# Three triangle layers on one core: the centring of the last group is placed behind the third projection, in another PSUM bank

## The edit

For groups 0 to 6 nothing changes. The four centring matmuls of group 7 are issued by TensorE behind the projection of set 2, and write bank 0 in place of bank 7. ScalarE's copy and square of group 7 stand behind the gates of set 2; they stood between the gates of set 0 and those of set 1. Set 2 waits for seven squares in place of eight, and the transposes of z groups 2 and later, the first of which take bank 0, wait for all eight. No arithmetic is added or removed.

```diff
--- before.py
+++ after.py
@@ -191,6 +191,10 @@
 
             return bank(g % 2)
 
+        def centre_bank(g):
+
+            return g % LAST
+
         def set_bank(t):
 
             return 2 + 2 * (t % 3)
@@ -506,15 +510,17 @@
                 for g in range(DIRECT):
                     act.wait_ge(s["centred"], g + 1)
                     act.activation(group(square, g), ps[:, g, :], ACT.Square).then_inc(s["squared"], 1)
-                centre_and_square(DIRECT, GROUPS - 1)
+                centre_and_square(DIRECT, LAST)
                 gate(0)
-                centre_and_square(GROUPS - 1, GROUPS)
                 if n == 0:
                     act.wait_ge(params_loaded[2], 16)
                     unfold(1)
                 gate(1)
                 keep_z(1)
                 gate(2)
+                act.wait_ge(s["centred"], GROUPS)
+                act.activation(group(centred, LAST), bank(centre_bank(LAST)), ACT.Copy)
+                act.activation(group(square, LAST), bank(centre_bank(LAST)), ACT.Square).then_inc(s["squared"], 1)
                 gate(3)
                 for g in range(1, GROUPS):
                     gate(SPS * g)
@@ -931,7 +937,8 @@
                     keep_busy(4, 2)
                 channel_norm(n, turn_last_back if n == 3 else lambda i: keep_busy(1 + 2 * i, 2))
 
-                for g in range(GROUPS):
+                def centre_group(g):
+
                     if n == 3 and g == 1:
                         pe.wait_ge(C["x_back"], GROUPS)
                     if g in SCALAR_NORMED:
@@ -939,9 +946,12 @@
                     else:
                         pe.wait_ge(s["normed"], sum(i not in SCALAR_NORMED for i in range(g + 1)))
                     for u in range(SPG):
-                        last = pe.matmul(ps[:, g, u * 128:(u + 1) * 128], strip(strip_raw, SPG * g + u), centre,
+                        last = pe.matmul(ps[:, centre_bank(g), u * 128:(u + 1) * 128], strip(strip_raw, SPG * g + u), centre,
                                          start=True, stop=True)
                     last.then_inc(s["centred"], 1)
+
+                for g in range(LAST):
+                    centre_group(g)
 
                 def turn_z(g):
 
@@ -950,6 +960,7 @@
                         pe.wait_ge(s["squared"], g + 1)
                     else:
                         wait_z(pe, n, g - 2)
+                        pe.wait_ge(s["squared"], GROUPS)
                     for u in range(SPG):
                         last = pe.transpose(z_bank(g)[:, u * 128:(u + 1) * 128], strip(centred, SPG * g + u), identity)
                     last.then_inc(s["z_turned"], 1)
@@ -969,10 +980,12 @@
                     if t % SPS == 0:
                         wait_z(pe, n, t // SPS)
                     if t < 3:
-                        pe.wait_ge(s["squared"], set_bank(t) + 2)
+                        pe.wait_ge(s["squared"], min(set_bank(t) + 2, LAST))
                     else:
                         pe.wait_ge(s["operands"], t - 2)
                     project(t)
+                    if t == 2:
+                        centre_group(LAST)
                     if t % SPS == 1 and t // SPS + 1 < GROUPS:
                         turn_z(t // SPS + 1)
                 if n == 0:
```

## The computation

```python
def triangle(z):                      # z: [i, j, 32], normalised over the grid for each channel
    zn = layernorm(z)                 # over the 32 channels of each position
    a = sigmoid(zn @ Wga + bga) * (zn @ Wla + bla)
    b = sigmoid(zn @ Wgb + bgb) * (zn @ Wlb + blb)
    k = einsum('imc,mjc->ijc', a, b)  # layers 1 and 3: 'ikc,jkc->ijc'
    return sigmoid(zn @ Wgo + bgo) * (layernorm(k) @ Wlo + blo)

for layer in (triangle_0, triangle_1, conv_2, triangle_3):
    x = x + layer(channel_norm(x))
```

## Baseline

| | |
|---|---|
| median of three executions | 308.17 us (307.95 to 309.38) |
| the profiled execution | 308.76 us, span 307.0 us |
| mean granted TensorE clock | 0.972 of full speed |
| TensorE matmuls busy | 259.6 us, 85% of the span |
| VectorE busy | 211.3 us, 69% |
| ScalarE busy | 169.0 us, 55% |
| GpSimd busy | 118.4 us, 39% |
| projections (L961), 384 matmuls | 67.6 us busy, 9.6 us idle before them |
| chain that ended last | TensorE 58%, VectorE 21%, GpSimd 7%, issue 6%, ScalarE 4% |

### Profiler output for the unedited kernel

The page is one execution under the profiler, slowest core; times in us unless marked ns, Lnnn a source line. Parts: engine busy times, 40 slices in busy tenths (PEclk is TensorE's granted clock), DMA queues, the critical chain, the costliest instruction groups (busy, mean ns, idle before and its releaser), DMA issues.

```text
span 307.0 us, 5344 instructions
## 1 busy us (share of the span) xinstructions
PE 259.6 (85%) x1761; PEld 193.6 (63%) x1761; DVE 211.3 (69%) x574; ACT 169.0 (55%) x323; POOL 118.4 (39%) x151
## 2 busy tenths in 40 slices
PE   2888799999988687999999868989769879999970
PEld 1776455799946573554998448854258635579940
DVE  0786955479269788659791884338998795559555
ACT  2668567685323577674834244255457748875410
POOL 1300078300665000699009630099940008000566
PEclk9999789999997999999999999999999999999995
DMA  7500000000000000000000000000000000000006
GB/s 233 224 2 2 0 0 2 0 2 0 3 0 1 2 0 0 2 0 1 2 1 2 0 0 2 0 3 0 0 0 2 0 1 2 0 2 0 2 35 239
DMA packets 2759, 5.91 MB, mean 19 GB/s; under 512 B 304, under 2 KB 432, under 8 KB 2736
## 3 DMA queue, kind: packets, MB, share of 16 engines
q1 hardware_dynamic: 2448, 4.93, 4.4%
q10 hardware_dynamic: 288, 0.68, 0.7%
HBM read 3.51 MB, written 2.10 MB: 18 GB/s over the span
## 4 chain that ended last, share of the span: by engine, by line
PE 58%; DVE 21%; POOL 7%; issue 6%; ACT 4%; DMA 2%; POOLq 1%; DVEq 0%; ACTq 0%; SPq 0%
PE ps L961 16%; PE ps L942 7%; PE ps L998 7%; PE ps L1022 6%; DVE stats L631 5%; PE ps L1006 4%; PE ps L954 4%; DVE ab L812 3%; PE ps L1016 3%; PE ps L1094 2%; PE ps L1028 2%; POOL strip_raw L437 2%; DVE ab L710 2%; DMA x<-x_grid 2%; DVE x L816 2%
## 5 line engine op out<-in xcount | busy, mean ns | idle before, releaser
L961 PE MATMUL ps<-w_folded,square 64*128 64x320 f32 x384 | 67.6, 470 | 9.6 <-DVE ab L714 3.7
L490 ACT ACTIVATE gates<-ps 128x384 f32<-128x384 f32 x96 | 47.0, 491 | 24.5 <-PE ps L961 22.7
L961 PEld LDWEIGHTS ps<-w_folded,square 64*128 64x128 f32 x384 | 33.7, 191 | 35.5 <-DVE ab L714 13.7
L714 DVE TENSOR_TENSOR ab<-ps,gates 128x256 f32<-128x256 f32 x88 | 37.1, 423 | 26.5 <-ACT gates L490 22.6
L399 POOL TENSOR_TENSOR ab<-gates,rstd x22 | 29.2, 1366 | 64.8 <-DVEq L794 64.8
L362 POOL TENSOR_TENSOR newton<-var,rstd 128x48 f32<-128x48 f32 x3 | 0.9, 286 | 81.3 <-DVE rstd L590 81.3
L812 DVE TENSOR_TENSOR ab<-ps,ab 128x512 f32<-128x512 f32 x24 | 16.0, 681 | 22.0 <-PE ps L1028 22.0
L472 ACT ACTIVATE strip_raw<-ps x24 | 14.2, 597 | 27.7 <-PE ps L902 18.9
L543 ACT ACTIVATE strip_raw<-ps x24 | 14.1, 597 | 24.3 <-PE ps L1016 24.1
L1022 PE MATMUL ps<-w_out_folded,strip_raw 128*128 128x128 f32 x192 | 26.0, 278 | 1.1 <-ACT strip_raw L543 1.1
L902 PE MATMUL ps<-params,x 128*128 128x128 f32 x96 | 17.5, 331 | 10.5 <-DMA params<-params_dram 4.7
(11 more groups left out here) (164 smaller groups left out, 517.8 us busy)
## 6 DMA issues: line engine op xcount, KB each, us to landing
x<-x_grid SPq DMA_DIRECT2D x8, 256.0 KB, 6.4
x_new_grid<-x SPq DMA_DIRECT2D x8, 256.0 KB, 2.0
params<-params_dram SPq DMA_DIRECT2D x1, 713.0 KB, 7.6
params<-params_dram ACTq DMA_DIRECT2D x1, 598.5 KB, 6.0
params<-params_dram ACTq DMA_DIRECT2D x1, 64.0 KB, 3.9
```

Of the source, the lines that this page charges most:

```text
L490: act.activation(dst, src[:, 0:GATES, :, :], ACT.Sigmoid).then_inc(s["gated"], 1)
L714: dve.tensor_tensor(dst, lin[:, GATES:PROJ, :, :], gate, ALU.mult).then_inc(s["operands"], 1)
L961: last = pe.matmul(ps[:, set_bank(t) + b, 0:FOLDED], strip(z_strips, t)[rows, :], w_folded[rows, :], start=True, stop=True)
```

## Timing with the edit

New time over old: 0.9883, so faster.

The changed kernel took 304.63 us (median of four, 304.58 to 305.21) against 308.11 us before (a fourth execution, 308.04 us, is added to the three of the table before): 3.5 us less, a ratio of 0.9883 with an interval of 0.9854 to 0.9911. The forecast was 304.0 us. Run again beside the kernel before (median 309.19 us), the changed kernel had a median of 306.72 us of six (304.47 to 309.09) and a ratio of 0.9888 (0.9856 to 0.992). Ratios leave out executions over 1.5% above the fastest of their kernel: 309.09 us here, and 310.22 us of the kernel with layer 0 as before.

A forecast was written before the change was run, and what follows sets the result against it. VectorE's waits on TensorE, then ScalarE, bound each triangle layer's start, TensorE the steady state. Gains of 1.3, 1.3 and about 1.4 us sum to 4.0, with 0.2 counted for the clock: 304.0 us, range 302.4 to 305.9.

The forecast's parts named there:

- Two waits of VectorE: Start of layers 1 and 3: z kept 0.58 us earlier, nearly all of 0.87 us before set 1 gone, 1.3 us each.
- Slack behind set 2: Group 7's moved work fits behind set 2: square ends near 246.0 us, set 3's gates near 246.4, wanted about 246.7.
- 1.4 us in layer 0: Layer 0: 0.73 to 1.0 us of the 2.25 us wait goes, with the 0.58 about 1.4 us; weight scaling stays ahead.
- The clock: Layer 0: 16 projections took 4.57 us at the lower clock; a denser stretch may avoid it, perhaps 1 us, 0.2 counted.
- The sum: Gains of the three triangle layers together: 1.3 us in layer 3, 1.3 in layer 1, about 1.4 in layer 0, 4.0 us.
- The way to the other side: Layers 1 and 3: lower clock for about two groups each, set 3's gates too late, 309 us; chance of slower 0.03.

## Afterwards

### Why the prediction was right, and where its terms were off

The forecast was 304.0 us, from 308.17 us; the kernel took 304.63 us, 3.5 us less than before (ratio 0.9883, 0.9854 to 0.9911). In the words used here a group is four of the 32 strips, z is the transposed group that VectorE or ScalarE keeps in SBUF, and a set is a quarter of a group's projections; ScalarE makes the gates of a set and VectorE its operands. A stage is measured from the first centring matmul of a layer to its first gapless projections, the first block of 16 matmul records in 2.60 us.

**The main cause.** In each of the three triangle layers VectorE had two waits in series, 0.58 us before it kept the first z and 0.87 us (in layer 0 2.25 us) before the operands of set 1. The change removed both (in layer 0 the first and 0.97 us of the second). The stages of layers 1 and 3 took 20.40 and 20.41 us before and 19.14 us after. With only TensorE's order changed (the centring of group 7 behind the transposes of z group 0) layer 3 took 19.87 us; with ScalarE's order changed as well, but group 7 still in bank 7, 19.81 us; with the full change 19.14 us. So of 1.27 us the first wait gave 0.54, the order on ScalarE alone 0.06, and the other bank together with the place behind set 2 gave 0.67; these last two were not run apart. Adding the four old matmuls to the full change, ahead of z, cost 0.54 to 0.55 us a layer: the parts add up. Between the stages and behind the last one all traces are alike to 0.1 us, but for a few drops of the clock (0.3 to 2.7 us), so that what a stage gained reached the end.

**Two waits of VectorE, 0.58 us and most of 0.87 us, to give 1.3 us a layer in layers 1 and 3: right.** Measured were 1.26 and 1.27 us, and behind this stretch the blocks of 16 projections took 2.60 us as before. Of the 0.93 us that left TensorE's path VectorE used 0.55 us; it was busy for the rest, as was said.

**Slack behind set 2, where the moved work was to fit on both engines: right, but thinner than stated.** The forecast put the end of the square near 246.0 us, 12.8 us after the first centring matmul, and the gates of set 3 0.3 us ahead of VectorE's need. The square ended 13.1 us after that matmul, the gates about 0.04 us ahead of the operands. The four moved matmuls (eight records) stood at 1.16 us busy, not the 0.93 us that was counted, and began 0.74 us after the projections of set 2 had begun. Had the gates of set 3 come much later, VectorE would have waited for them and given part of the gain back; that danger was closer than it seemed.

**1.4 us in layer 0, where the scaling of weights stays ahead of set 1's gates: nearly right.** At full clock the old order took 21.81 us (the kernel before with filler matmuls) and the new one 20.28 us: 1.53 us. The wait before set 1's operands fell from 2.25 to 1.28 us, 0.97 us, the upper end of the 0.73 to 1.0 that was given.

**The clock, 0.2 us counted and perhaps 1 us: mis-read.** The step read the lower clock from a chain piece of 16 projections that took 4.57 us and not 2.60 us, and thought that a denser stretch may avoid it. That is no measure of the clock: with layer 0 in the old order and a shorter drop the same piece took 3.83 us and the stage 21.80 us, no more than at full clock. VectorE bounds that stretch, and only the part of the drop beyond 38 us cost anything: 22.89 - 21.80 = 1.09 us in the profiled execution, where VectorE was busy for only 1.42 us of 2 from 38 to 40 us, against 1.93 us with the shorter drop. That is the size that was given, but it was no steady cost: fillers that kept the clock of that stretch up gave a ratio of 1.001 (0.9987 to 1.0033). What the step left out is that the clock may fall elsewhere after the change. In both traces of the changed kernel it was at half speed at the start of the convolution, and the way from the gapless projections of layer 1 to the convolution's block of 56 records took 63.41 and 63.43 us, where the kernel before took 62.87 us and, with fillers, 62.89 us.

**The sum.** The order alone is worth 1.53 + 1.26 + 1.27 = 4.06 us, against a forecast of 4.0. The medians differ by 3.5 us, and the interval of the ratio allows 2.7 to 4.5 us. The 0.54 us that the convolution's start took more, in both traces of the changed kernel, is the size of what is missing; executions without a trace cannot be divided so, and that the medians differ by just this is not shown. The two profiled spans differ by 4.6 us because the clock moved there both ways: 4.06 us, and 1.09 us in layer 0, less 0.54 us in the convolution. For the partial kernels the stages add up to about what their ratios say: 1.6 us and 1.6 us with TensorE's order alone, 2.5 us and 2.7 us with layer 0 as before, 2.4 us and 2.8 us with the four matmuls put back. Run again, the change gave nearly the same ratio, 0.9888, though its six executions lay between 304.47 and 309.09 us: those at a mean granted clock of 0.985 took 304.47 and 304.92 us, the others, at 0.959 to 0.976, 306.16 us and more.

**The way to the other side**, half clock in layers 1 and 3 and a time of 309 us, did not come: both ran at a granted clock of 1.00 through this stretch in the first trace of the changed kernel. The danger was real in kind, though. In one execution of the changed kernel the half clock (0.50) held from 226 to 232 us, TensorE's fillers ahead of layer 3 took 4.27 us instead of 2.40 us, layer 3 began to centre 2.8 us later, and the whole took 307.29 us against 304.58 us; 2.5 us of that came from this drop.

The Trainium skill, page "TensorE: Matmul & The Clock Gate", section "What's actually happening", tells of two levels of the array's clock, 1.2 and 2.4 GHz, and says that the place where the clock changes differs between runs of one kernel. By that rule the traces agree: the stretches read 0.50 and 1.00, or a mixture, and the same old order of layer 0 had its drop end near 40.7 us in one trace and near 38.2 us in another, of a kernel whose other layers were changed. The page "Perfetto Trace Analysis", section "Optimizing Tensor Performance", advises that independent matmul groups rotate through different PSUM banks, so that emptying one overlaps the next group's matmuls. The runs agree: with group 7 left in bank 7 TensorE waited 0.97 us for ScalarE before set 2, and putting it in bank 0, with its place behind set 2, was worth 0.67 us a layer.

### What to carry to other kernels

Where an in-order queue holds work that nobody needs yet ahead of work that somebody waits for, count the wait of the consumer, not the length of the work moved: 0.93 us of matmuls gave 0.55 us. Reordering alone may only pass the wait on to the next user of the same buffer (0.06 us gained here); with another buffer, which also allowed a later place, 0.67 us more was gained. Judge such a change by the length of its stage in the trace, and compare with stages at the same granted clock, because one drop of the clock moved a whole execution by 2.5 us here. Then compare the stretches between the stages too: that is where the 0.54 us in the convolution shows.

### What the runs showed of the hardware

- A drop to half clock cost nothing while VectorE bounded the stretch: with it, from about 34.8 to 38.2 us, layer 0 took 21.80 us; at full clock 21.81 us. A drop in the kernel before around 92 to 96 us, with VectorE busy all the time, was free as well: 64.03 us between two stages, against 64.01 us at full clock.
- The drop moves. The old order of layer 0 was at half clock until about 40.7 us in one trace, until about 38.2 us in a second, and with the fillers not at all. The changed kernel had it around 182 us in both of its traces, where it cost 0.5 us, and in one of them at 226 to 232 us as well.
- Filler matmuls that keep TensorE busy can come to stand on the path when the clock has fallen: the same fillers (ten records) took 4.27 us at half clock, on the chain, and 2.40 us at full, when the chain went through VectorE. With TensorE's order alone the fillers ahead of layer 1 came onto the chain in the same way (3.35 us for eight records, clock 0.50 to 0.69), and centring began 0.3 us later than elsewhere.
- Eight records of centring matmuls took 0.93 us within a run of 64 (7.41 us), and 1.16 us when they stood alone.
